# Two-layer decoder on one core: the scores less their maximum in two GpSimd halves, GpSimd's group work behind the shift, agent and fp8 parts later

## The chip, the cores and the metric

The kernel runs on one core of a Trainium2 chip. The metric is the device time of one execution in microseconds; of each kernel several executions are taken and the median stands. The core has five engines that run their own instruction streams side by side and meet through semaphores: TensorE (PE: matmuls and transposes, into PSUM), VectorE (DVE), ScalarE (ACT), GpSimd (POOL) and SyncE (SP), which here only starts transfers.

## The reference

Two decoder layers on x of 32 sequences x 128 tokens x 128 channels, with a context of 120 tokens. Six stages, each followed by a residual sum and a layer norm:

```
x = _layernorm(x + _L0_attn_ref(x, ...))      # A
x = _layernorm(x + _L0_xattn_ref(x, ctx, ...))  # B
x = _layernorm(x + _L0_ffn_ref(x, ...))       # C: 8 experts, top 2
x = _layernorm(x + _L1_attn_ref(x, ...))      # D: "agent"
x = _layernorm(x + _L1_xattn_ref(x, ctx, ...))  # E
x = _layernorm(x + _L1_ffn_ref(x, ...))       # F: fp8 product
```

A is causal attention of 16 heads of 8 channels. Beside the usual softmax over keys it needs column sums of the attention weights of the first 64 queries, scaled by a decay, which weigh keys and values for a linear term:

```
att = jax.nn.softmax(scores, axis=-1)
awc = att.reshape(b, H, r, seg, L) * jnp.exp(index_decays)[None, :, None, :, None]
pcs = awc.sum(axis=-2)
...
w = w / (w.sum(axis=-1, keepdims=True) + NOISE_EPS)
kv = jnp.einsum('bhrs,bshd,bshe->brhde', w, k, v)
```

B and E are cross attention with 16 heads. C runs every expert on every token and weighs the two best. D ("agent") is a chain of eleven small products and two softmaxes per group. F rounds to fp8 by hand and multiplies.

## The kernel before, in words

The 32 sequences are 8 groups of 4. One sequence in stage A, B or E is a *slot*. A written-out plan (`ORDER`, `slots`, lines 43 to 100) gives each slot a step t of 0 to 118; in step t five slots are in work at once, at lags 0 to 4: `f` (lag 0) is projected and split, `g` (lag 1) gets its scores and their maxima, `h` (lag 2) gets the scores again, transposed, shifted by the maximum, and exponentials, `v` (lag 3) is multiplied with the values, `c` (lag 4) finishes what only A has. The expert products of C fill the gaps (`GATES`, `VALUES`). From step 39 on the plan repeats every 12 steps: four A slots, four E slots, four B slots and the experts of one group. In that part A slots of a group have steps 39 to 42, 51 to 54, 63 to 66 and 75 to 78. The group work of C, D and F has due steps: `X`, `Y`, `W` (lines 64 to 67), for instance Y = 45 for group 2 and W = 50 for group 1. `misc_products` (line 70) gives TensorE's products of agent and fp8 a step and one of three places in it (0 in front, 1 behind the second scores, 2 at the end).

Each engine's program is one function `step(t)` that calls its pieces in a fixed order (TensorE line 807, ScalarE 999, GpSimd 1180, VectorE 1558); an engine does nothing out of this order, and a piece waits on semaphores. The chain that the change touches goes like this for a slot:

- TensorE `scores(g, half)` (line 559) makes the scores of two of four column blocks a half; VectorE `scores` (1261) adds the mask into `sc`, and `maxima` (1275) reduces a half to `smax`. One buffer `sc` and two of `smax` serve all slots.
- GpSimd `shift(h)` (1062), in the step behind, turns the maxima into two rows of `split` in four small operations (lines 1069 to 1075), and TensorE `queries_T(h)` (574, matmuls of line 581) transposes them. `scores_T` then makes shifted scores.
- For A alone, GpSimd `first_shift(h)` (1077, operation of line 1083) takes `sc` of the first 64 queries less the maximum into `Pq`, in one operation of 64 partitions x 1024. ScalarE `first_exp` (919) exponentiates it. In the next step TensorE `back_pcs(v)` (627, matmuls of line 637) sums its columns. As `sc` is one buffer, VectorE's `scores` of the next slot wait on `s_first` until `Pq` is done. `Pq` has two buffers, so `first_shift` also waits on `s_pcsT` for `back_pcs` of two slots before.
- VectorE `back_y(v)` (1287, `yo` on line 1303) stands behind `scores(g, 0)` in VectorE's order. TensorE's `back_pcs` and `back_yT` (line 668) wait for it.
- GpSimd `front_split(f)` (1047, lines 1045 to 1060) rounds queries and keys of the new slot into parts; TensorE `scores_split` (532, line 541) transposes them as the first thing of the next step.

GpSimd's order in a step is: shift, first_shift, additions of expert results (`ffn_add`, line 1140), `misc_early` (weights, `ffn_start`, mask parts of E: four operations, lines 1095 to 1101), `back_rstd`, `front_split`, and last `misc_late` (1170): `group_rstd` of C, D and F (line 1111, `grsC`, `grsD`, `grsF`) and the fp8 operations (`fp8_copy`, `fp8_scaled` line 1150, `fp8_round` lines 1156 and 1158). VectorE's order at the end of a step is: the product of place 2 (agent parts 2, 7 and 11, `dacc` on line 1492, or `fp8_finish`, line 1514), `maxima(g, 1)`, expert work, and `misc(t, 2)` with the statistics for `grsD` (`gveD`).

## Time and profile before

| what | value |
|---|---|
| median of 3 runs | 1600.43 us (1589.12 to 1601.9) |
| profiled execution, its own time | 1608.39 us |
| its span, first to last instruction | 1606.6 us |
| busy in the span | PE 1324.0 us (82%), PE weight loads 912.1, DVE 1056.8 (66%), ACT 774.7 (48%), POOL 672.1 (42%) |
| mean granted clock of TensorE | 0.891 of 2.4 GHz |
| stretches of the four repeats with granted clock 0.5, start (us) | 584.7, 632.5, 796.3, 943.1, 973.8, 990.9, 1124.0 (3.4 each), 1154.7 (6.8) |
| DMA | 24.64 MB, 15 GB/s on average |

How to read it: times are counted from the first instruction. A timeline row has start, duration, engine, line of the kernel, operation, what it writes and reads, and the count of instructions merged into it; brackets at its end give the idle time of the engine just ahead of it and what ended that. Rows of the waits have line waited from and for, total us, how many times, and the longest. A row of a stretch has its length and then the busy us (and instructions) of PE, PE weight loads, DVE, ACT, POOL, then the granted clock, DMA share and GB/s; the sum row also has means.

### The profile page before, as it was taken

Reading aid. Unit: us, or ns where it says so; the run is one execution under the profiler, and the core shown is the slowest. Engines: PE = TensorE matmul, PEld = TensorE weight load, DVE = VectorE, ACT = ScalarE, POOL = GpSimd, SP = SyncE. Lnnn points to the kernel's source line nnn. Section 1 sums busy time; section 2 is a strip of 40 time slices with the busy share of each in tenths; the row PEclk is TensorE's granted clock in tenths of the full one; section 3 lists DMA queues with packets and bytes.
Section 4 is the critical chain, followed back from the end, with each engine's and each line's share of the span. In section 5 each row is a group of like instructions: output and inputs, shape, how many; then the busy total and the mean of one; then the engine's idle time right before and its main releaser. Section 6 shows DMA issues by size and latency. Waiting matters only on the chain. (4 is left out here: it accounts for less than half of the span.)

```text
span 1606.6 us, 35841 instructions
## 1 busy us (share of the span) xinstructions
PE 1324.0 (82%) x13578; PEld 912.1 (57%) x13578; DVE 1056.8 (66%) x2600; ACT 774.7 (48%) x1427; POOL 672.1 (42%) x1211
## 2 busy tenths in 40 slices
PE   3868989989988987899878987898878988997674
PEld 1545556656655664566556664566556666665452
DVE  3565566686558775876768775877668766556353
ACT  1423455645545455555555555555455555434131
POOL 3543322432452346433653346333553544343521
PEclk9765599999979999999999999999899998898555
DMA  5100000100000100010000100010000000100000
GB/s 138 44 8 7 8 2 14 33 1 14 1 8 2 33 7 8 8 33 8 1 8 8 33 7 8 8 33 8 1 1 14 20 1 8 26 1 23 10 8 7
DMA packets 43290, 24.64 MB, mean 15 GB/s; under 512 B 23408, under 2 KB 42992, under 8 KB 43120
## 3 DMA queue, kind: packets, MB, share of 16 engines
q1 hardware_dynamic: 40704, 21.43, 5.0%
q8 instruction: 110, 1.80, 0.4%
q10 hardware_dynamic: 2416, 0.91, 0.2%
q14 instruction: 60, 0.49, 0.1%
HBM read 20.24 MB, written 2.10 MB: 14 GB/s over the span
## 5 line engine op out<-in xcount | busy, mean ns | idle before, releaser
L915 ACT ACTIVATE P<-pR 120x512 f32<-120x512 f32 (+1 forms) x384 | 208.4, 595 | 255.8 <-PE pR L601 255.3
L706 PE MATMUL pY<-w,ffn_buf 128*128 128x128 f32 (+1 forms) x1536 | 215.0, 284 | 16.5 <-DVE ffn_buf L1436 16.3
L1282 DVE TENSOR_REDUCE smax<-sc 128x8 f32<-128x960 f32 (+1 forms) x192 | 224.9, 1171 | 4.1 <-DVE dcol L1465 0.4
L1106 POOL TENSOR_TENSOR rstd<-ve,half 128x1 f32<-128x1 f32 x96 | 54.4, 567 | 407.8 <-DVE ve L1360 407.8
L1272 DVE TENSOR_TENSOR sc<-pR,mask 128x480 f32<-128x480 f32 x256 | 155.7, 650 | 90.3 <-PE pR L570 57.3
L706 PEld LDWEIGHTS pY<-w,ffn_buf 128*128 128x128 f32 (+1 forms) x1536 | 191.7, 194 | 30.0 <-issue 22.0
L1045 POOL TENSOR_SCALAR split<-qk 128x128 f16<-128x128 f32 (+1 forms) x288 | 89.2, 334 | 225.9 <-ACT vaug L890 160.9
L1272 DVE TENSOR_TENSOR sc<-pR,causal 128x512 f32<-128x512 f32 x128 | 82.1, 683 | 88.6 <-PE pR L570 51.3
L900 ACT ACTIVATE splitT<-pM 128x1024 f16<-128x1024 f16 x96 | 98.6, 1027 | 79.5 <-PE pM L541 79.0
L615 PE MATMUL pO<-P,vaug 120*32 120x128 f32 (+1 forms) x3072 | 119.9, 304 | 4.6 <-ACT P L915 4.3
L907 ACT ACTIVATE qT<-pM 128x512 f16<-128x512 f16 x96 | 57.3, 597 | 135.6 <-PE pM L581 135.6
L1140 POOL TENSOR_TENSOR acc<-acc,ffn_buf 128x512 f32<-128x512 f32 x64 | 81.2, 1268 | 82.2 <-DVE ffn_buf L1436 80.3
L615 PEld LDWEIGHTS pO<-P,vaug 120*32 120x32 f32 (+1 forms) x3072 | 88.9, 121 | 43.1 <-issue 26.9
L555 PE MATMUL pR<-ident_parts,mp 128*120 128x256 f16 x512 | 96.2, 306 | 18.1 <-DVE sc L1272 16.4
L1448 DVE TENSOR_TENSOR ffn_buf<-pA,ffn_buf 128x512 f32<-128x512 f32 (+1 forms) x122 | 83.6, 686 | 31.9 <-issue 14.3
L965 ACT ACTIVATE ffn_buf<-pA 128x512 f32<-128x512 f32 (+1 forms) x124 | 73.8, 596 | 46.2 <-PE pA L723 44.2
L624 PE MATMUL pO<-ident,oT 128*128 128x128 f32 x384 | 69.4, 308 | 29.9 <-ACT oT L939 29.8
L601 PE MATMUL pR<-qT,splitT 26*120 26x128 f16 (+1 forms) x1536 | 91.7, 241 | 0.0
L601 PEld LDWEIGHTS pR<-qT,splitT 26*120 26x120 f16 (+1 forms) x1536 | 60.3, 128 | 55.2 <-issue 55.2
L570 PEld LDWEIGHTS pR<-splitT 24*128 24x128 f16 x1536 | 48.4, 98 | 75.4 <-issue 64.5
L555 PEld LDWEIGHTS pR<-ident_parts,mp 128*120 128x120 f16 x512 | 65.0, 148 | 44.7 <-DVE sc L1272 30.0
L570 PE MATMUL pR<-splitT 24*128 24x120 f16 (+1 forms) x1536 | 82.5, 228 | 9.0 <-ACT splitT L900 5.6
(263 smaller groups left out, 2934.2 us busy)
## 6 DMA issues: line engine op xcount, KB each, us to landing
mask_twice<-in_mask SPq DMA_DIRECT2D x32, 120.0 KB, 3.1
x0T<-in_xT SPq DMA_DIRECT2D x8, 256.0 KB, 2.7
x<-in_x SPq DMA_DIRECT2D x8, 256.0 KB, 2.8
out<-yout SPq DMA_DIRECT2D x8, 256.0 KB, 2.3
ctxBT<-in_ctxT SPq DMA_DIRECT2D x8, 240.0 KB, 2.7
ctxET<-in_ctxT SPq DMA_DIRECT2D x8, 240.0 KB, 3.3
mask<-in_mask SPq DMA_DIRECT2D x8, 240.0 KB, 2.9
ffn_buf<-in_w SPq DMA_DIRECT2D x1, 1408.0 KB, 7.5
```

The lines of the kernel that those rows point to most:

```text
L555: pe.matmul(r[:, :, SEG * q:SEG * q + SEG], mp0[:, q, :] if st == "B" else mp1[:, n % 2, q, b, :], ident_parts[:].unsqueeze(1).to_broadcas ...
L570: last = pe.matmul(out[:, m * g:m * g + m], splitT[r0:r0 + 24, u % 2, 0, g, :], splitT[r0:r0 + 24, u % 2, 1, g, 0:m], start=True, stop=True)
L601: last = pe.matmul(out[0:m, 128 * g:128 * g + 128], splitT[r0:r0 + 26, u % 2, 1, g, 0:m], qT2[r0:r0 + 26, g, :], start=False, stop=True, s ...
L615: last = pe.matmul(pO[TERM * j:TERM * j + VW, 128 * g:128 * g + 128], vaug[0:m, u % DEEP, NQ * g + j, :], P[0:m, j, g, :], start=True, sto ...
L706: last = pe.matmul(pY[:, 128 * b:128 * b + 128], Hh[0:m, c % 4, 128 * b:128 * b + 128], w2[0:m, e, q, :], start=(q == 0 and b == 0), stop= ...
L900: act.activation(splitT[:, u % 2].rearrange("p r g c -> p (r g c)"), m16, ACT.Copy)\
L915: act.activation(P[0:mw(st), j, :, :], bank_of("T", k, j)[0:mw(st), :].rearrange("p (g c) -> p g c", g=NQ), ACT.Exp).then_inc(s_exp, 1)
L1045: return pool.tensor_scalar(out, in_, 1.0, 1.0, ALU.mult, ALU.mult)
L1140: pool.tensor_tensor(acc[:, n % 2], acc[:, n % 2], yw[:, e % 2], ALU.add).then_inc(s_acc, 1)
L1272: dve.tensor_tensor(sc[:, j, :, 0:m], bank_of("S", k, j)[:, 0:NQ * m].rearrange("p (g c) -> p g c", g=NQ), mask.unsqueeze(1).to_broadcast( ...
L1282: dve.tensor_reduce(smax[:, u % 2, js, :], sc[:, js, :, 0:mw(st)], AX.X, ALU.max).then_inc(s_max, 1)
L1448: dve.tensor_tensor(Hh[0:m, c % 4, :], expert_bank("V", n, c)[0:m, :], G[0:m, c % 4, :], ALU.mult).then_inc(s_h, 1)
```

## The change

`first_shift` becomes two operations of half the columns. The half 0 of a slot runs a step sooner, in the step of its scores, behind GpSimd's `misc_then` and ahead of `back_rstd` and `front_split`, and waits for the first maxima alone; the half 1 runs where the whole was, behind `shift`. `s_first` counts two a slot, and VectorE's `scores` and `maxima` and ScalarE's `first_exp` wait for the counts that belong to it. `misc_late`, the last thing of GpSimd's step t, becomes `misc_first`, behind shift and half in step t + 1. VectorE's product of place 2 goes behind the second maxima and the expert work there. The fp8 transposes of TensorE go from place 0 to place 1 of their step, and the fp8 product goes from place 2 to place 0 of the next step.

```diff
@@ -78,7 +78,7 @@
                              ((y + 3, 0), ("agent", 5, n)), ((y + 3, 1), ("agent", 6, n)), ((y + 3, 2), ("agent", 7, n)),
                              ((y + 4, 1), ("agent", 8, n)), ((y + 5, 0), ("agent", 9, n)),
                              ((y + 5, 1), ("agent", 10, n)), ((y + 5, 2), ("agent", 11, n)),
-                             ((w + 3, 0), ("fp8 xT", 0, n)), ((w + 3, 2), ("fp8 product", 0, n))):
+                             ((w + 3, 1), ("fp8 xT", 0, n)), ((w + 4, 0), ("fp8 product", 0, n))):
             assert place not in misc
             misc[place] = entry
     return misc
@@ -921,7 +921,7 @@
                 if st != "A":
                     return
                 na = n * NB + b
-                act.wait_ge(s_first, na + 1)
+                act.wait_ge(s_first, 2 * na + 2)
                 t = Pq[0:SEG, b % 2].rearrange("p j g c -> p (j g c)")
                 act.activation(t, t, ACT.Exp).then_inc(s_first_exp, 1)
 
@@ -1074,14 +1074,16 @@
                 pool.wait_ge(s_rest, k + 1)
                 pool.tensor_scalar(small, nrest[:], -1.0 / SMALL, None, ALU.mult).then_inc(s_shift, 1)
 
-            def first_shift(slot):
+            def first_shift(slot, half):
 
                 st, b, n, k, u = slot
                 if st != "A":
                     return
+                js = slice(2 * half, 2 * half + 2)
+                pool.wait_ge(s_max, 2 * k + half + 1)
                 reach(pool, s_pcsT, n * NB + b - 1)
-                pool.tensor_tensor(Pq[0:SEG, b % 2], sc[0:SEG, :, :, 0:SEG],
-                                   smax[0:SEG, u % 2].unsqueeze(3).to_broadcast([SEG, NJ, NQ, SEG]), ALU.subtract)\
+                pool.tensor_tensor(Pq[0:SEG, b % 2, js], sc[0:SEG, js, :, 0:SEG],
+                                   smax[0:SEG, u % 2, js].unsqueeze(3).to_broadcast([SEG, 2, NQ, SEG]), ALU.subtract)\
                     .then_inc(s_first, 1)
 
             def mask_parts(n, q):
@@ -1157,7 +1159,17 @@
                 pool.wait_ge(s_fpool, 3 * n + 2)
                 pool.tensor_tensor(fq[:, 2], fq[:, 0], fq[:, 1], ALU.subtract).then_inc(s_fpool, 1)
 
-            def misc_early(t):
+            def misc_first(t):
+
+                for n in range(NG):
+                    if t == Y[n] + 1: group_rstd("C", n)
+                    if t == Y[n] + 6: group_rstd("D", n)
+                    if t == W[n] + 1: fp8_copy(n)
+                    if t == W[n] + 2: fp8_scaled(n)
+                    if t == W[n] + 3: fp8_round(n)
+                    if t == W[n] + 6: group_rstd("F", n)
+
+            def misc_then(t):
 
                 if t == 3: split_weights(w1h, w1l, 0)
                 if t == 7: split_weights(v1h, v1l, 1)
@@ -1167,32 +1179,23 @@
                     if t == IN["E", n] - 3: mask_parts(n, 0)
                     if t == IN["E", n] - 1: mask_parts(n, 1)
 
-            def misc_late(t):
-
-                for n in range(NG):
-                    if t == Y[n]: group_rstd("C", n)
-                    if t == Y[n] + 5: group_rstd("D", n)
-                    if t == W[n]: fp8_copy(n)
-                    if t == W[n] + 1: fp8_scaled(n)
-                    if t == W[n] + 2: fp8_round(n)
-                    if t == W[n] + 5: group_rstd("F", n)
-
             def step(t):
-                f, h, v, c = (slot_at(t - lag) for lag in (0, 2, 3, 4))
+                f, g, h, v, c = (slot_at(t - lag) for lag in (0, 1, 2, 3, 4))
                 gates, vals, rest = GATES.get(t), VALUES.get(t), VALUES.get(t - 1)
                 alone = None if gates else vals
                 if h: shift(h)
-                if h: first_shift(h)
+                if h: first_shift(h, 1)
                 ffn_add(VALUES.get(t - 2), 3)
                 if GATES.get(t - 1): ffn_add(rest, 0)
+                misc_first(t)
                 ffn_add(rest, 1)
-                misc_early(t)
+                misc_then(t)
                 ffn_add(alone, 0)
+                if g: first_shift(g, 0)
                 if v and v[0] != "A": back_rstd(v)
                 if f: front_split(f)
                 ffn_add(rest, 2)
                 if c and c[0] == "A": back_rstd(c)
-                misc_late(t)
 
             program(step)
 
@@ -1268,7 +1271,7 @@
                 for j in (2 * half, 2 * half + 1):
                     dve.wait_ge(s_score, 4 * k + (j + 1))
                     reach(dve, s_max, 2 * k - 1 + half)
-                    reach(dve, s_first, a_slots(k))
+                    reach(dve, s_first, 2 * a_slots(k) - 1 + half)
                     dve.tensor_tensor(sc[:, j, :, 0:m], bank_of("S", k, j)[:, 0:NQ * m].rearrange("p (g c) -> p g c", g=NQ),
                                       mask.unsqueeze(1).to_broadcast([128, NQ, m]), ALU.add).then_inc(s_masked, 1)
 
@@ -1278,7 +1281,7 @@
                 js = slice(2 * half, 2 * half + 2)
                 dve.wait_ge(s_masked, 4 * k + 2 * half + 2)
                 reach(dve, s_shift, k - 1)
-                reach(dve, s_first, a_slots(k - 1))
+                reach(dve, s_first, 2 * a_slots(k - 1))
                 dve.tensor_reduce(smax[:, u % 2, js, :], sc[:, js, :, 0:mw(st)], AX.X, ALU.max).then_inc(s_max, 1)
 
             def oview():
@@ -1588,10 +1591,10 @@
                 expert_weigh(rest, 3)
                 expert_weigh(alone, 1)
                 expert_hidden(joined, 2)
-                misc_product(t, 2)
                 if g: maxima(g, 1)
                 expert_weigh(joined, 0)
                 expert_hidden(joined, 3)
+                misc_product(t, 2)
                 misc(t, 2)
 
             dve.wait_ge(s_setup_pool, 1)
```

## Rows read from the trace of the kernel before

**Rows 1.** Page, busy time of the engines:

```profile
PE 1324.0 (82%) x13578; PEld 912.1 (57%) x13578; DVE 1056.8 (66%) x2600; ACT 774.7 (48%) x1427; POOL 672.1 (42%) x1211
```

**Rows 2.** Busy time by stretches: sum of four repeats (577 to 1300), two stretches of one:

```profile
sum 723.00, PE 615.35 PEld 423.95 DVE 524.17 ACT 387.80 POOL 336.84; mean PE 153.84 PEld 105.99 DVE 131.04 ACT 96.95 POOL 84.21
...
757.00:769.00 12.00, 9.65 (x109) 6.69 (x110) 10.53 (x32) 5.12 (x11) 3.69 (x7) 1.00 0.01 2
...
802.50:819.00 16.50, 12.00 (x155) 7.74 (x156) 9.47 (x19) 11.10 (x20) 12.41 (x16) 1.00 0.06 18
```

**Rows 3.** Waits of TensorE from 757 to 938 us:

```profile
PE pO L637 <- DVE yo L1303: 5.4, 4, 3.5
...
PE pM L581 <- POOL split L1075: 3.5, 2, 2.4
```

**Rows 4.** Timeline of TensorE:

```profile
31.97 1.04 PE L541 MATMUL pM<-ident,split 128*128 128x128 f16 x8 [2.00 <-POOL split L1060]
...
445.19 0.61 PE L581 MATMUL pM<-ident,split 128*128 128x128 f16 x4 [1.28 <-POOL split L1075]
...
449.78 1.08 PE L637 MATMUL pO<-Pq,carry_w 128*32 128x64 f32 x32 [2.70 <-DVE yo L1303]
...
764.08 0.40 PE L581 MATMUL pM<-ident,split 128*128 128x128 f16 x4 [2.35 <-POOL split L1075]
...
790.54 0.40 PE L581 MATMUL pM<-ident,split 128*128 128x128 f16 x4 [1.11 <-POOL split L1075]
...
794.51 0.30 PE L668 MATMUL pO<-ident,yo 128*128 128x128 f32 x1 [2.24 <-DVE yo L1303]
...
811.63 0.65 PE L637 MATMUL pO<-Pq,carry_w 128*32 128x64 f32 x32 [3.53 <-DVE yo L1303]
...
818.92 0.62 PE L541 MATMUL pM<-ident,split 128*128 128x128 f16 x8
...
823.13 0.39 PE L732 MATMUL pA<-gTh,v1h 128*128 128x512 f16 x1 [1.17 <-DVE ffn_buf L1448]
...
835.22 0.62 PE L541 MATMUL pM<-ident,split 128*128 128x128 f16 x8
```

**Rows 5.** Timeline of VectorE, steps 50 to 55:

```profile
758.00 1.13 DVE L1492 SCALAR_TENSOR_TENSOR dacc<-pR,dcol,xc 128x128 f32<-128x128 f32 x4 [1.15 <-PE pR L743]
...
792.59 1.29 DVE L1272 TENSOR_TENSOR sc<-pR,causal 128x512 f32<-128x512 f32 x2 [3.31 <-POOL Pq L1083]
...
802.40 1.13 DVE L1518 SCALAR_TENSOR_TENSOR facc<-pR,fsc,bias 128x128 f32<-128x128 f32 x4
...
804.29 1.22 DVE L1282 TENSOR_REDUCE smax<-sc 128x8 f32<-128x1024 f32 x1
...
821.03 1.32 DVE L1328 TENSOR_SCALAR rsum<-rsum,mix 64x16 f32<-64x16 f32 x1
```

**Rows 6.** Timeline of GpSimd, steps 52 to 55:

```profile
787.89 1.27 POOL L1158 TENSOR_TENSOR fq<-fq 128x512 f32<-128x512 f32 x1
...
805.60 0.34 POOL L1069 TENSOR_SCALAR split<-smax 128x16 f16<-128x16 f32 x1 [3.20 <-DVE smax L1282]
...
834.28 0.42 POOL L1060 TENSOR_TENSOR split<-qk,split 128x128 f16<-128x128 f32 x1
```

**Rows 7.** Single lines: count, ns min/median/max, first and last start:

```profile
L1083 POOL TENSOR_TENSOR Pq<-sc,smax x32: 1892/1894/1897, 34.2 to 1199.8; 64x1024 f32<-64x1024 f32 x32
...
L1150 POOL TENSOR_TENSOR fq<-xf,fsc x8: 1035/1039/1042, 593.7 to 1590.7; 128x512 f32<-128x512 f32 x8
...
L1328 DVE TENSOR_SCALAR rsum<-rsum,mix x32: 233/235/1644, 59.9 to 1230.9; 64x16 f32<-64x16 f32 x32
```

**Rows 8.** Stretches at half clock: the eight summed, two more summed, a long one:

```profile
sum 30.60, PE 29.88 PEld 16.43 DVE 16.33 ACT 9.01 POOL 7.21; mean PE 3.73 PEld 2.05 DVE 2.04 ACT 1.13 POOL 0.90
...
sum 17.10, PE 13.91 PEld 9.22 DVE 9.39 ACT 4.54 POOL 10.65; mean PE 6.95 PEld 4.61 DVE 4.69 ACT 2.27 POOL 5.33
...
89.80:202.40 112.60, 91.28 (x757) 59.63 (x756) 64.11 (x131) 41.61 (x79) 41.65 (x81) 0.50 0.03 8
```

## The prediction

> **What bounds the kernel now.** First the page's busy row: TensorE works 1324.0 us, 82% of the span, more than any other engine [rows 1], so what has to be found is what stops it. Then the table by stretches: from 577 us on the plan repeats every twelve steps, and four repeats fill 723 us with TensorE busy 153.8 us in each, so about 27 us of a repeat are waits of TensorE [rows 2]. I take one repeat, 757 to 938 us (steps 51 to 62), and read its waits: the longest are 5.4 us for VectorE's `yo` ahead of `back_pcs` and 3.5 us for GpSimd's shift ahead of `queries_T` [rows 3]. Then the timeline of TensorE says where they lie: 2.35 us on the shift in step 51 (764.08), 1.11 us on the shift and 2.24 us on `yo` in step 53 (790.54, 794.51), 3.53 us on `yo` in step 54 (811.63), 1.17 us on VectorE's `expert_hidden` in step 55 (823.13) [rows 4]. The timelines of VectorE and GpSimd say what is behind each [rows 5, 6]: in step 51 `grsD` runs ahead of the shift; in step 53 the second rounding operation of `fp8_round` ends at 789.16 and the shift only then starts; in steps 53 and 54 the scores of VectorE wait 3.3 us for `Pq`, and `yo` stands behind those scores. So TensorE waits at the end of a chain maxima, shift, `Pq`, scores, `yo`, and all three parts of the change touch that chain.
>
> **First half of Pq a step sooner.** The one operation of 64x1024 takes 1.894 us, 32 times. No 64x512 of this kind is in the trace; its cost lies between half of that, 0.95, and more than half. The nearest row, `fp8_scaled`, has the same 512 elements a partition and also a broadcast operand: 1.039 us [rows 7]. I take 1.04, so the pair costs 2.08, 0.19 more in each of 32 steps, on GpSimd. What was between the maxima and VectorE's next scores was shift and whole `Pq`; now those scores wait for a half that is done a step before.
>
> Step 53. VectorE is free for the scores 3.3 us before it starts them at 792.59 [rows 5], and TensorE's score products lie before that. So `yo` comes 3.3 us earlier, and `back_yT`, at 794.51 now, goes at about 791.15: 3.36 sooner. In it are the four transposes of `fp8_xT`, which come back later in the step, while the four products of `fp8_product` leave it for the next; I set the two equal. Step 53 gains 3.35 us. Its wait on the shift has to be gone for that: `fp8_round` (two operations of some 1.27) now runs behind shift and half, so the shift starts behind `ffn_add`, 2.6 us earlier, against 1.11 wanted.
>
> Step 54. `fp8_finish` leaves the place ahead of the second maxima: from 802.40 to 804.29, 1.9 us [rows 5]. The shift, at 805.60 [rows 6], therefore starts 1.9 us sooner. `yo` no longer waits for `Pq`, and `back_pcs` could go 3.1 us sooner (3.53 less some 0.4, an estimate, for `fp8_product`). But GpSimd is full here: from 805.60 to TensorE's transposes at 818.92 it runs shift, `Pq`, `ffn_add`, the four mask operations and `front_split`, 13.3 us; it is busy 12.4 of 16.5 us there, and 3.2 of the rest lie ahead of the shift, so there is no pause [rows 2, 6]. With the halves it is 13.5. It starts 1.9 sooner, so the transposes at 818.92 come 1.8 sooner, not 3.1 [rows 4, 6]. I take 1.8; 3.1 is what it gives if GpSimd keeps up.
>
> Step 55. `rsum`'s last operation, 0.235 us as a rule, took 1.32 there and 1.644 at most [rows 5, 7]; `Pq` runs at that time; with a half it is held some 0.3 instead of 1.1, and the 1.17 us wait of TensorE behind it shrinks by 0.75. But the half for the next slot now stands ahead of `front_split`, which ends at 834.70 for transposes at 835.22, 0.5 us of cover [rows 4, 6]. 834.70 less 0.75 plus 1.04 is 835.0: 0.2 us gained.
>
> The Trainium skill, SBUF — State Buffer, section "Who interferes with whom", says that VectorE and GpSimd share one pair of ports, held for a whole instruction, and that it catches single-input VectorE operations in their doubled mode and those with two inputs in SBUF. The `rsum` row agrees, 0.235 against 1.644 us. The rule also speaks against the change: the new half falls where VectorE adds `bias` to `res`, both in SBUF, in the sixteen A steps with a B slot three behind; held each time for 1.04 us that is 17 us, and the sum would be 27 instead of 44. Since neither half nor that meeting is in the trace, it stays in the range.
>
> The half waits for two things more on GpSimd's queue: the first maxima of its own slot, and `back_pcs` of two slots before in the same step. Behind it are `back_rstd` and `front_split`. In step 54 GpSimd comes to the half only behind the mask operations, some 3 us after both; elsewhere `back_pcs` stands behind `yo` and the maxima end last. If that cover were gone, `front_split` would be late: that is the slower rival.
>
> **Group work behind the shift.** In step 51 the shift starts behind `grsD`, which waits for VectorE's statistics. With the shift first, and with agent part 11 behind the maxima, TensorE would not wait its 2.35 us; but VectorE is then last: from 757 to 769 us it is busy 10.5 of 12, and 1.15 of the rest is its wait for agent's product ahead of the maxima [rows 2, 5]. That is what it gains, as the maxima now fill it. I take 1.05 (bounds 0 and 2.35). The moved operations come later by shift and half, 2.5 us at most; their readers stand behind VectorE's next scores and `yo`, which come no sooner than the shift's end. Without that cover it is one wait of up to 1 us for each of eight groups.
>
> **Agent parts 2 and 7** go behind the maxima too; what reads them stands behind `queries_T` of the next step, which needs those maxima: nothing. `fp8_xT` and `fp8_product` only change places in TensorE's order.
>
> **Sum.** A repeat gains 1.05 + 3.35 + 1.8 + 0.2 = 6.4, four of them 25.6. The same two waits stand once more at 445.19 and 449.78, 1.28 and 2.70: 4.0 [rows 4]. In step 1 the half stands ahead of a `front_split` that TensorE already waits for (31.97) [rows 4]: 1 us lost. After 1300 us I count nothing. That makes 28.6.
>
> **The clock.** Eight stretches between 577 and 1300 us, 30.6 us together, have a granted clock of 0.5 (1.2 GHz), with TensorE busy 29.9 of them; two more, 17.1 us with 13.9 busy, lie at 444 to 472 us [rows 8]. The rest of those repeats has 2.4 GHz. They begin within some six us behind waits that go: 584.7, 943.1 and 1124.0 behind that on the shift in step 51's place, 632.5 and 990.9 behind those on `yo` in step 54's place, 796.3, 973.8 and 1154.7 behind those of step 53, so I let them go with the waits: half of 29.9, 15 us. The other two, 7 us, I keep for the low end. Bounds: 0 and 22. The Trainium skill, TensorE: Matmul & The Clock Gate, section "A second HAM failure mode: psum-queue depth-cycling", has the engine swing between the levels where it idles briefly and often; these rows agree, and by that rule the 15 us are part of the gain.
>
> 28.6 + 15 = 43.6. The profiled execution took 1608.39 us (span 1606.6), 8 above the median of the three runs, 1600.43, which themselves spread over 13. Own time would be 1565; from the median I say **1557 us**.
>
> **Rivals.** (1) *Only the waits of steps 51 and 53 go, the clock stays.* 4 x 4.4 + 1 = 19: 1581. For it: VectorE is busy 131 of 181 us in a repeat and takes over as last in 51; against it: its pause in step 54 goes as well. (2) *The waits move to TensorE's transposes for `front_split`,* and what is left is within 1%, say 1592. For it: step 54, where GpSimd has no pause; against it: it is the only such step in a repeat. (3) *Slower: the queue of GpSimd.* The half stands ahead of `front_split` in 32 A steps and holds it until the first maxima are done. It decides where maxima, 1.04 of the half and 1.8 of the splits end after TensorE comes to its transposes, and the cover that can be seen is 0.5 us (step 55). If it decides everywhere, 32 x 1.04 = 33 is lost, the waits on `yo` turn into waits on the split, and of the gains only some 8 stay: 25 slower, 1625. Against it: only steps 54 and 55 of a repeat have GpSimd that near to TensorE [rows 4, 6]. (4) *Better: the long stretch at half clock,* 89.8 to 202.4 us with TensorE busy 91.3 [rows 8], rises sooner because less waiting lies ahead of it: 45 us at most, half of that taken, 1535.
>
> **Chances.** Forecast 0.59 (its own range 1540 to 1572), (1) 0.20, (2) 0.09, (3) 0.04, (4) 0.08. A measurement tells about 1% from no change, 16 us. Faster by over 1%: 0.59 + 0.20 + 0.08 = 0.87; within 1%: 0.09; slower: 0.04. The range, 1530 to 1586, holds forecast, (1) and most of (4); the port rule's 17 us and the clock's 0 to 22 lie in it.
>
> **What would show it.** VectorE's wait for `Pq` and TensorE's waits of over 2 us on `yo` and on the shift gone in the four repeats, each 172 to 175 us instead of 181; the half at about 1.04 us; a new or longer wait on `front_split` in step 55 of each repeat, about 1.3 us; VectorE last in step 51; full clock from 577 to 1300 us. Wrong would be: waits on `front_split` in most A steps (3), a repeat of 176 us or more with the half-clock stretches still there (1), or `res` with `bias` at over 1 us (the ports).

## The result, and the profile after

The changed kernel took 1540.97 us (median of 4 runs, 1537.3 to 1544.01) against 1601.16 for the kernel before beside it (4 runs): a ratio of 0.9625, 95% interval 0.9553 to 0.9698. The prediction was 1557, with a range from 1530 to 1586. The profiled execution took 1538.93 us, its span is 1537.1, and the mean granted clock 0.921.

The busy row of the page, which answers to [rows 1]:

```profile
PE 1285.7 (84%) x13578; PEld 890.9 (58%) x13578; DVE 1054.3 (69%) x2600; ACT 774.3 (50%) x1427; POOL 678.1 (44%) x1243
```

TensorE issues the same 13578 matmuls in 38.3 us less of busy time (1324.0 to 1285.7), and its mean granted clock rose from 0.891 to 0.921: that part of the gain is clock. The span is 69.5 us shorter, so the other 31.2 are waits. GpSimd has 32 operations and 6.0 us more. Three stretches of the changed kernel, up to the first transposes of step 39, from there to step 87 (the four repeats) and the rest; columns as in [rows 2], the granted clock third from the end:

```profile
0.00:557.20 557.20, 458.88 (x4800) 309.63 (x4800) 360.72 (x867) 275.79 (x505) 223.29 (x436) 0.90 0.09 23
557.20:1249.10 691.90, 607.29 (x6818) 422.84 (x6816) 529.41 (x1292) 387.43 (x713) 341.24 (x625) 0.99 0.05 12
1249.10:1537.10 288.00, 219.50 (x1965) 158.43 (x1962) 164.18 (x443) 111.12 (x210) 113.55 (x183) 0.79 0.05 12
```

The same cut of the execution before has lengths of 577.8, 724.0 and 304.8 us with TensorE busy 476.7, 616.4 and 230.9. Waits (length less busy) and clock (busy) therefore fell by 2.8 and 17.8, by 23.0 and 9.1, and by 5.4 and 11.4 us. The four repeats, each cut at its first transposes, last 173.3, 171.0, 170.7 and 176.9 us instead of 180.0, 177.7, 181.1 and 185.2.

Inside a repeat, three of TensorE's longer waits in steps 51 to 62 (line waited from and for, total us, times, longest), which answer to [rows 3]:

```profile
PE pA L732 <- DVE ffn_buf L1451: 3.4, 3, 1.3
...
PE pM L541 <- POOL split L1060: 2.6, 5, 1.0
...
PE pO L637 <- DVE yo L1306: 2.1, 4, 0.8
```

The 5.4 us on `yo` ahead of line 637 (`back_pcs`) are 2.1, the 3.5 us on the shift (line 581) are no longer among the waits. Among the longest left are the one on `expert_hidden` (line 732) and the one of the transposes of `front_split` (line 541), which grew from 0.9 to 2.6 us. TensorE's timeline of these steps, for [rows 4]; the rows of line 541 are where steps 53, 54, 55 and 56 begin:

```profile
736.97 0.30 PE L668 MATMUL pO<-ident,yo 128*128 128x128 f32 x1 [0.47 <-DVE yo L1306]
...
757.49 0.62 PE L541 MATMUL pM<-ident,split 128*128 128x128 f16 x8 [0.18 <-POOL split L1060]
...
770.11 0.62 PE L541 MATMUL pM<-ident,split 128*128 128x128 f16 x8
...
784.71 0.62 PE L541 MATMUL pM<-ident,split 128*128 128x128 f16 x8 [0.99 <-POOL split L1060]
...
789.02 0.39 PE L732 MATMUL pA<-gTh,v1h 128*128 128x512 f16 x1 [1.27 <-DVE ffn_buf L1451]
...
801.65 0.62 PE L541 MATMUL pM<-ident,split 128*128 128x128 f16 x8 [0.48 <-POOL split L1060]
```

From row to row, step 53 now lasts 12.6 us, step 54 14.6 and step 55 16.9. VectorE's and GpSimd's rows in the same place, for [rows 5, 6]:

```profile
773.54 1.29 DVE L1275 TENSOR_TENSOR sc<-pR,causal 128x512 f32<-128x512 f32 x2 [2.16 <-PE pR L570]
...
786.81 1.43 DVE L1331 TENSOR_SCALAR rsum<-rsum,mix 64x16 f32<-64x16 f32 x1
```

```profile
771.21 0.35 POOL L1069 TENSOR_SCALAR split<-smax 128x16 f16<-128x16 f32 x1 [1.20 <-DVE smax L1285]
...
775.04 1.82 POOL L1097 TENSOR_SCALAR mp<-mask_twice 128x480 f16<-128x480 f32 x1
...
781.69 1.04 POOL L1085 TENSOR_TENSOR Pq<-sc,smax 64x512 f32<-64x512 f32 x1
...
784.22 0.43 POOL L1060 TENSOR_TENSOR split<-qk,split 128x128 f16<-128x128 f32 x1
...
786.06 1.04 POOL L1085 TENSOR_TENSOR Pq<-sc,smax 64x512 f32<-64x512 f32 x1
787.06 1.15 POOL L1126 TENSOR_TENSOR gTl<-gT,gTh 128x512 f16<-128x512 f32 x1
```

VectorE's scores wait for TensorE now, not for `Pq`. In step 54 GpSimd goes from 771.21 to 784.65 without a pause, through shift, half 1, `ffn_add`, the four mask operations, half 0 and `front_split`, and TensorE waits 0.99 us for it at 784.71. In step 55 VectorE's last operation of `rsum` takes 1.43 us, across the end of half 1 and to the end of the operation behind it. Single lines, for [rows 7] (count, ns min/median/max):

```profile
L1085 POOL TENSOR_TENSOR Pq<-sc,smax x64: 1032/1036/1045, 30.3 to 1146.9; 64x512 f32<-64x512 f32 x64
...
L1331 DVE TENSOR_SCALAR rsum<-rsum,mix x32: 234/1078/2048, 60.5 to 1178.2; 64x16 f32<-64x16 f32 x32
...
L1357 DVE TENSOR_TENSOR res<-res,bias x32: 291/292/294, 115.1 to 1290.0; 128x128 f32<-128x128 f32 x32
```

The half costs 1.036 us, as taken (1.04). But the median of `rsum`'s operation rose from 0.235 to 1.078 us, while `bias` plus `res` (line 1357) stayed at 0.292.

### The profile page after: what moved, and what is told of

The parts are those of the page before. It is cut to its first block and busy times, and to the rows that moved or that the text cites. A ratio compares the mean times of both kernels' runs of the same rounds, so it can differ in the third digit from the quotient of the medians.

```text
span 1537.1 us, 35931 instructions
## 1 busy us (share of the span) xinstructions
PE 1285.7 (84%) x13578; PEld 890.9 (58%) x13578; DVE 1054.3 (69%) x2600; ACT 774.3 (50%) x1427; POOL 678.1 (44%) x1243
## 5 line engine op out<-in xcount | busy, mean ns | idle before, releaser
L706 PE MATMUL pY<-w,ffn_buf 128*128 128x128 f32 (+1 forms) x1536 | 212.7, 282 | 11.6 <-DVE ffn_buf L1439 11.5
L1451 DVE TENSOR_TENSOR ffn_buf<-pA,ffn_buf 128x512 f32<-128x512 f32 (+1 forms) x122 | 83.6, 685 | 45.2 <-PE pA L734 29.8
L555 PE MATMUL pR<-ident_parts,mp 128*120 128x256 f16 x512 | 92.3, 297 | 20.6 <-DVE sc L1275 19.0
L541 PE MATMUL pM<-ident,split 128*128 128x128 f16 x768 | 65.4, 234 | 33.8 <-POOL split L1060 33.7
L1085 POOL TENSOR_TENSOR Pq<-sc,smax 64x512 f32<-64x512 f32 x64 | 66.3, 1036 | 59.3 <-DVE smax L1285 56.7
```

Of the source, the lines that this page charges most:

```text
L555: pe.matmul(r[:, :, SEG * q:SEG * q + SEG], mp0[:, q, :] if st == "B" else mp1[:, n % 2, q, b, :], ident_parts[:].unsqueeze(1).to_broadcas ...
L706: last = pe.matmul(pY[:, 128 * b:128 * b + 128], Hh[0:m, c % 4, 128 * b:128 * b + 128], w2[0:m, e, q, :], start=(q == 0 and b == 0), stop= ...
L1451: dve.tensor_tensor(Hh[0:m, c % 4, :], expert_bank("V", n, c)[0:m, :], G[0:m, c % 4, :], ALU.mult).then_inc(s_h, 1)
```

## The experiments

For each kernel: median, ratio to the kernel before on the same chip with its 95% interval (that of split_and_rsum leaves out its longest run, 1529.81; the median of its other five is 1515.94), and of its profiled execution the length of the four repeats, TensorE's busy time in them, the difference of these two (waits), and the time there at half clock (1.2 GHz).

| kernel | median us | ratio (interval) | repeats | busy | waits | half clock |
|---|---|---|---|---|---|---|
| before | 1601.16 | 1 | 724.0 | 616.4 | 107.6 | 30.6 |
| before_again | 1599.22 | 1.0005 (0.9975 to 1.0035) | 724.1 | 616.2 | 107.9 | 30.6 |
| halves_only | 1593.37 | 0.9964 (0.9941 to 0.9987) | 712.3 | 615.8 | 96.5 | 30.6 |
| whole_moved | 1546.57 | 0.9667 (0.9641 to 0.9693) | 688.9 | 603.8 | 85.1 | 3.4 |
| changed | 1540.97 | 0.9625 (0.9553 to 0.9698) | 691.9 | 607.3 | 84.6 | 10.2 |
| after_again | 1547.10 | 0.9647 (0.9608 to 0.9685) | 691.9 | 607.4 | 84.5 | 10.2 |
| product_ahead | 1565.38 | 0.9784 (0.9743 to 0.9826) | 700.4 | 611.6 | 88.8 | 17.0 |
| group_last | 1554.89 | 0.9704 (0.9655 to 0.9754) | 696.7 | 610.2 | 86.5 | 17.0 |
| fp8_places_before | 1554.68 | 0.9716 (0.9677 to 0.9755) | 699.4 | 610.1 | 89.3 | 17.0 |
| mask_sooner | 1559.82 | 0.9736 (0.9696 to 0.9776) | 705.3 | 609.5 | 95.8 | 27.3 |
| half_behind_split | 1527.44 | 0.9549 (0.9525 to 0.9573) | 686.0 | 608.3 | 77.7 | 13.6 |
| no_rsum_scale | 1523.00 | 0.9520 (0.9478 to 0.9562) | 680.9 | 605.2 | 75.7 | 6.8 |
| split_and_rsum | 1520.46 | 0.9477 (0.9428 to 0.9525) | 671.7 | 601.8 | 69.9 | 0 |
| split_in_pieces | 1525.01 | 0.9532 (0.9501 to 0.9563) | 674.2 | 603.2 | 71.0 | 3.4 |

Lengths of the steps of a repeat in us, from the first transposes of line 541 to the next, the shortest of the four repeats without half clock in it or in the step ahead (where there is none, without half clock in it; a star where that fails too):

| kernel | 51 | 52 | 53 | 54 | 55 | 56 | 57 |
|---|---|---|---|---|---|---|---|
| before | 14.4 | 13.2 | 16.0 | 16.4 | 16.3 | 15.4 | 15.4 |
| halves_only | 14.4 | 14.0 | 13.6 | 16.5 | 17.3 | 15.0 | 15.4 |
| whole_moved | 13.2 | 13.3 | 13.5 | 14.4 | 16.3 | 15.4 | 15.4 |
| changed | 13.2 | 13.5 | 12.6 | 14.6 | 16.9 | 15.0 | 15.4 |
| product_ahead | 14.6 | 13.5 | 12.6 | 14.6 | 16.9 | 15.0 | 15.4 |
| group_last | 13.4 | 14.0 | 13.2 | 14.6 | 16.9 | 15.0 | 15.4 |
| fp8_places_before | 13.2 | 13.5 | 13.5* | 15.1 | 16.9 | 15.0 | 15.3 |
| mask_sooner | 13.8 | 13.3 | 12.6 | 13.5 | 17.3 | 15.0 | 15.3 |
| half_behind_split | 13.2 | 13.3 | 12.7 | 13.6 | 15.2 | 15.4 | 15.4 |
| no_rsum_scale | 13.2 | 13.5 | 12.6 | 14.6 | 15.6 | 15.0 | 14.2 |
| split_and_rsum | 13.2 | 13.3 | 12.6 | 13.6 | 15.1 | 15.4 | 14.2 |

**The kernel before once more** (no edit).

> The kernel before, unchanged, to see how much of the clock is a matter of the execution. If the half-clock stretches belong to the program's waits: the same program shows them in nearly the same places again (the long one from 90 to 202 us, those at 444 and 465, six or more of the eight of 577 to 1300), TensorE busy 1324 us within 8, time 1590 to 1612. If they belong to the execution: other places, TensorE busy differing by 15 us or more, and the long stretch shorter or gone; then part of the 38 us by which TensorE's busy time fell with the change (1324.0 to 1285.7) is not the change's.

The same cut of this execution as above, and last the stretch in which the first execution had one long half-clock stretch [rows 8]:

```profile
0.00:574.00 574.00, 468.47 (x4799) 315.37 (x4800) 365.36 (x866) 276.06 (x505) 221.30 (x421) 0.88 0.08 22
574.00:1298.10 724.10, 616.20 (x6818) 424.72 (x6816) 524.94 (x1290) 387.06 (x713) 336.77 (x604) 0.98 0.05 12
1298.10:1602.80 304.70, 230.93 (x1965) 165.51 (x1963) 167.97 (x445) 111.42 (x210) 114.53 (x186) 0.75 0.04 11
89.40:202.00 112.60, 86.28 (x824) 55.99 (x823) 69.17 (x145) 45.87 (x88) 41.68 (x82) 0.64 0.03 8
```

The outcome lies between the two. The repeats are the same to 0.2 us, and so is everything behind them, with 30.6 us at half clock in the repeats both times and the stretches of 444 to 472 us back at 441.0 and 461.5. But the long stretch broke up after 54.6 us: clock 0.64 and busy 86.28 instead of 91.28 there, 1315.6 in all. So some 8 of the 38 us of clock come and go without the change.

**The halves alone, and everything but the halves.** The first is the kernel before with the split of `first_shift`, the second the changed kernel with one whole operation behind the shift. Only the calls are shown; the body of `first_shift` and the counts that wait for it follow them:

```diff
 halves_only
-                if h: first_shift(h)
+                if h: first_shift(h, 1)
...
+                if g: first_shift(g, 0)
 whole_moved
-                if h: first_shift(h, 1)
+                if h: first_shift(h)
...
-                if g: first_shift(g, 0)
```

> The kernel before with the two halves alone; GpSimd's group work, VectorE's product of place 2 and the fp8 places stay. Theory from the order of GpSimd: VectorE's wait for Pq goes, but in step 51 (2.4 us) and step 53 (1.1 us) the shift stays behind GpSimd's group work, and in step 54 GpSimd is full and TensorE comes to its transposes no sooner. A repeat gains 2.2 to 2.5 us of waits, all of it in step 53; with 2.7 at the wait on yo at 449.8 that is 12, and with 5 to 10 of clock 1580 to 1590. Rival, the wait for Pq is what bound the repeats: the halves bring most of the 6 us of waits a repeat, 1555 to 1565.

> The changed kernel with the one whole operation for Pq, behind the shift as before; the group work behind the shift, VectorE's product behind the second maxima and the fp8 places stay changed. Theory: the wait on the shift in step 51 goes (1.2 to 1.7), in step 53 the shift and with it Pq come 2.6 sooner, so 2.5 of the 3.4 go, in step 54 shift and Pq come 1.9 sooner: 5.5 us of waits a repeat, 22 in four, and the clock's part with them, 1550 to 1560; VectorE still waits for Pq, 0.7 to 1.4 us in steps 53 and 54. Rival, Pq bound: VectorE's waits for Pq stay near 3.3 and the time is 1585 or more.

TensorE's timeline of halves_only in steps 51 to 54:

```profile
752.30 0.40 PE L581 MATMUL pM<-ident,split 128*128 128x128 f16 x4 [2.36 <-POOL split L1075]
...
774.17 1.13 PE L706 MATMUL pY<-w,ffn_buf 128*128 128x128 f32 x8 [2.09 <-DVE ffn_buf L1439]
...
781.17 0.40 PE L581 MATMUL pM<-ident,split 128*128 128x128 f16 x4 [1.12 <-POOL split L1075]
...
797.59 1.08 PE L637 MATMUL pO<-Pq,carry_w 128*32 128x64 f32 x32 [2.32 <-DVE yo L1306]
```

The wait on the shift in step 51 stays (2.36 us) and step 54 is as long as before: as the order of GpSimd had it. Step 53 gains 2.4 us, the wait of 1.12 on the shift stays, as expected. But 0.8 is lost in step 52 and 1.0 in step 55, and the clock gives nothing in the repeats, so only 0.36% is left: 1593.37 us, 3 above the expected range. VectorE's rows in steps 52 and 55 and GpSimd's half in step 52 show the first two:

```profile
771.64 1.04 DVE L1357 TENSOR_TENSOR res<-res,bias 128x128 f32<-128x128 f32 x1
...
808.25 1.77 DVE L1331 TENSOR_SCALAR rsum<-rsum,mix 64x16 f32<-64x16 f32 x1
```

```profile
771.49 1.03 POOL L1085 TENSOR_TENSOR Pq<-sc,smax 64x512 f32<-64x512 f32 x1 [0.32 <-DVE smax L1285]
```

The addition of `bias` lies beside the half and takes 1.04 us instead of 0.29, in each of the four repeats; `rsum` takes 1.77 in this one and 1.42 to 1.43 in the other three. whole_moved came out as its theory had it in the waits, 22.5 us gone for 22 expected, and at 1546.57 us 3 below the expected range. But VectorE still waits for `Pq`, 0.74 us in step 53 as expected and 3.33 in step 54, far more:

```profile
764.14 1.29 DVE L1272 TENSOR_TENSOR sc<-pR,causal 128x512 f32<-128x512 f32 x2 [0.74 <-POOL Pq L1083]
...
777.62 1.29 DVE L1272 TENSOR_TENSOR sc<-pR,causal 128x512 f32<-128x512 f32 x2 [3.33 <-POOL Pq L1083]
```

Step 54 is 2.0 us shorter than before all the same (16.4 to 14.4), so what TensorE's time hung on there was not VectorE's wait for `Pq`, and the rival fails. The two parts don't add up: on top of the others the halves take 0.5 us of waits from the four repeats, and the intervals of the two ratios overlap. By the steps they gain 0.9 in step 53 and 0.4 in step 56 there and lose 0.2, 0.2 and 0.6 in steps 52, 54 and 55.

**Half 0 behind front_split.**

```diff
-                if g: first_shift(g, 0)
                 if v and v[0] != "A": back_rstd(v)
                 if f: front_split(f)
+                if g: first_shift(g, 0)
                 ffn_add(rest, 2)
```

> The changed kernel with half 0 behind front_split instead of ahead of it. Theory, that the half holds front_split where GpSimd is full: TensorE's wait on front_split falls from 33.7 us to about 24 (in each repeat 1.0 us in the step from 54 to 55 and 0.5 in the next go, and some 3 us before 560 us), GpSimd's half comes 1.8 us later and nobody waits for it, so 5 to 9 us less than the changed kernel: ratio to it 0.994 to 0.997. Rival: the wait only moves, to VectorE's expert_hidden behind rsum in step 55, and the time is that of the changed kernel within 0.2%. Second rival: VectorE's next scores wait for the later half, and it is slower by up to 1%.

TensorE's waits over the whole span, first in the changed kernel and then here, and the line of `rsum` here:

```profile
PE pM L541 <- POOL split L1060: 33.7, 42, 3.2
...
PE pA L732 <- DVE ffn_buf L1451: 20.1, 20, 1.6
```

```profile
PE pM L541 <- POOL split L1060: 23.6, 29, 2.7
...
PE pA L732 <- DVE ffn_buf L1451: 12.1, 14, 1.1
```

```profile
L1331 DVE TENSOR_SCALAR rsum<-rsum,mix x32: 233/234/1252, 58.2 to 1165.8; 64x16 f32<-64x16 f32 x32
```

The wait on the splits went from 33.7 to 23.6 us, and nobody waits for the later half. Beyond that, TensorE comes to step 55 a us sooner, so `rsum` starts ahead of half 1: its median is 0.234 us again, and the wait on `expert_hidden` falls from 20.1 to 12.1. The first rival had that link, with the wrong sign. With 12 to 16 us less than the changed kernel by the ratios, the gain is above the 5 to 9 expected; 6.9 of it are waits in the repeats.

**The mask operations one and two steps sooner.**

```diff
-                    if t == IN["E", n] - 3: mask_parts(n, 0)
-                    if t == IN["E", n] - 1: mask_parts(n, 1)
+                    if t == IN["E", n] - 4: mask_parts(n, 0)
+                    if t == IN["E", n] - 3: mask_parts(n, 1)
```

> The changed kernel with the mask parts of E one step sooner (first four operations) and two steps sooner (second four), so that step 54 of each repeat has none. Theory, that the mask parts fill GpSimd in step 54: TensorE's wait of 1.0 us on front_split in the next step goes in every repeat, step 54 is 0.5 to 1 us shorter, rsum meets other GpSimd work or none; 6 to 14 us less than the changed kernel, near half_behind_split's 1527. Rival, that half 0 itself holds front_split by what it waits for (maxima, back_pcs): the wait of 1.0 us stays and the time is that of the changed kernel within 3 us.

The steps bear out the theory, the time does not: 1559.82 us, 13 more than after_again on the same chip. Step 54 is 13.5 us instead of 14.6 and the wait on the splits behind it is gone: the mask operations were what filled GpSimd. But 1.0 us of it is lost again in each repeat: `rsum` now starts a little sooner in half 1 and is held for 1.80 us, which makes step 55 0.4 longer, and step 51 is 0.6 longer. The rest comes once: in step 83 GpSimd waits for the mask's transfer, which SyncE starts no sooner than before, and TensorE waits 14.0 us behind it. VectorE in step 55; SyncE's issue of the transfer for step 83 (3.2 us to landing, by the page of the profile); GpSimd there, in a row that does not name the transfer, which `mask_parts` waits for in the code:

```profile
790.40 1.80 DVE L1331 TENSOR_SCALAR rsum<-rsum,mix 64x16 f32<-64x16 f32 x1
```

```profile
1209.02 2.96 SPq L440 DMA_DIRECT2D mask_twice<-in_mask  x4
```

```profile
1214.25 1.82 POOL L1097 TENSOR_SCALAR mp<-mask_twice 128x480 f16<-128x480 f32 x1 [16.30 <-issue]
```

**rsum without its last operation, alone and with the half behind front_split, and that with the weights' subtraction in four pieces.** The reciprocal of 1 - mix is worked out once at the start:

```diff
-                dve.tensor_scalar(rsum[SEG:128, :], pB[SEG:128, 128:128 + H], EPS, None, ALU.add)\
+                dve.tensor_scalar(rsum[SEG:128, :], pB[SEG:128, 128:128 + H], EPS, mix[SEG:128, 3:4], ALU.add, ALU.mult)\
...
-                dve.tensor_scalar(rsum[SEG:128, :], rsum[SEG:128, :], mix[SEG:128, 3:4], None, ALU.mult)\
-                    .then_inc(s_lin_ev, 1)
 split_in_pieces
+                for i in range(4):
+                    last = pool.tensor_tensor(flat(lo)[:, i * c:i * c + c], t[:, i * c:i * c + c],
+                                              flat(hi)[:, i * c:i * c + c], ALU.subtract)
```

> The changed kernel without the last operation of rsum (line 1331): the sum is multiplied by the reciprocal factor in the operation that reads PSUM, ahead of the reciprocal, the same value in one operation less. Theory, that GpSimd holds this operation (median 1.08 us instead of 0.235) and that TensorE waits for what stands behind it: the 32 operations, 27 us of VectorE's time, go, TensorE's wait of line 732 falls from 20.1 us to 12 to 14, and the time by 6 to 9 us. Rival: the hold passes to the next operation of VectorE, or another wait takes its place, and the time is that of the changed kernel within 2 us.

> Half 0 behind front_split and rsum without its last operation, together. In half_behind_split rsum was already held in few places (median 0.234 us, 13.4 us in all, of which 7.5 are the operations themselves), so I expect 1 to 4 us less than 1527. Rival, the two gains add up: 1519 to 1521.

> split_and_rsum with GpSimd's two long subtractions for the weights (5.5 us each, line 1122) cut into four operations each. Theory: in six of eight profiles with a whole subtraction and rsum's last operation VectorE's add of ylin to yo at about 100 us is held for 4.1 us by v1l, in the others it just slips in ahead of it, and this is what spreads the runs of one kernel over 10 to 24 us. In pieces it is held 1.5 us at most: the step there is always 13 to 14 us instead of 18.6, the runs lie within 10 us, and the median is at the fast end of split_and_rsum, 1506 to 1513. Rival: the spread is of the clock's own and stays, with a median of 1516 to 1521.

TensorE's wait on `expert_hidden` in no_rsum_scale:

```profile
PE pA L732 <- DVE ffn_buf L1449: 5.9, 8, 1.0
```

From 20.1 to 5.9 us: the held operation was in TensorE's way, in step 55 (16.9 to 15.6) and in step 57 (15.4 to 14.2). The gain, 24 us against after_again on the same chip, is more than twice what was expected; of the 29.8 us between the two profiled executions (spans 1548.2 and 1518.4) 18.2 are waits and 11.6 clock. Only 8.8 of the waits lie in the repeats. Another 4.2 are a single wait of TensorE on `yo` near 100 us, 5.29 us in after_again and 1.06 here (the last section tells of it), so part of the surplus may not be the edit's. Together with the half behind `front_split` another 5.8 us of waits go from the repeats and the whole of their half clock. That is the fastest kernel of the study, 1520.46 us, 26.6 below after_again on its chip. It lies 2.5 us below the expected 1523 to 1526 and within the rival's 1519 to 1521; but the rival added up a gain of 6 to 9 us where 24 was measured, and 24 and 12 to 16 do not add up to 26.6. Its runs spread from 1506 to 1530, so its lead over no_rsum_scale is not shown.

In pieces, the spread shrank to 1521.7 to 1528.5, as expected, but the median, 1525.01, is above both the 1506 to 1513 of the theory and the rival's 1516 to 1521: GpSimd's rounding operation ahead of the pieces (`v1h`, 2.54 us) holds VectorE's norm `xa` for 2.70 us, step 7 is 16.0 us, and `yo` still takes 1.53 (VectorE's timeline):

```profile
94.90 2.70 DVE L1377 TENSOR_SCALAR xa<-res,mv,rstd 128x128 f32<-128x128 f32 x1
...
99.21 1.53 DVE L1346 TENSOR_TENSOR yo<-yo,ylin 64x128 f32<-64x128 f32 x1
```

The expectation spoke of six of eight profiles in which `v1l` holds `yo`; it is seven of eight.

**The other three parts, each undone alone in the changed kernel.** VectorE's product of place 2 ahead of the second maxima; GpSimd's group work last in the step; the fp8 products in their old places:

```diff
 product_ahead
+                misc_product(t, 2)
                 if g: maxima(g, 1)
...
-                misc_product(t, 2)
 group_last
-                misc_first(t)
...
+                misc_late(t)
 fp8_places_before
-                             ((w + 3, 1), ("fp8 xT", 0, n)), ((w + 4, 0), ("fp8 product", 0, n))):
+                             ((w + 3, 0), ("fp8 xT", 0, n)), ((w + 3, 2), ("fp8 product", 0, n))):
```

> The changed kernel with VectorE's product of place 2 (agent parts 2, 7, 11 and fp8_finish) ahead of the second maxima again, all else as changed. Theory: in step 51 the maxima stand behind agent part 11 and TensorE waits for the shift again, 1.2 us or more; in step 54 fp8_finish is 1.9 us ahead of the maxima and GpSimd, full there, brings the transposes 1.9 us later. A repeat loses 3.0 to 3.6 us of waits, four 12 to 14, and 2 to 4 at 430 to 460 us; 14 to 22 with the clock's part: ratio to before 0.972 to 0.978. Rival, GpSimd's group work alone held the shift: it loses at most 4 us.

> The changed kernel with GpSimd's group work as the last thing of a step again, all else as changed. Theory: in step 51 the shift stands behind grsD, whose statistics VectorE now takes behind the maxima, so TensorE waits 2.4 us or more for the shift; in step 53 the shift starts behind fp8_round and TensorE waits 1.1 us for it. A repeat loses 2.3 to 3.5 us of waits, four 9 to 14: ratio 0.970 to 0.977. Rival, the halves and VectorE's product alone made the gain: it loses at most 4 us.

> The changed kernel with the fp8 transposes and the fp8 product of TensorE in their old places. Theory, as counted: they only change places, no wait of TensorE changes by over 0.3 us a repeat, and the time is that of the changed kernel, 1537 to 1550. Rival: in step 53 the four transposes at the front wait for fp8_round, which now runs behind shift and half, 1 us or more a repeat, so 4 to 8 us are lost.

TensorE's timeline of each, in this order:

```profile
751.19 0.30 PE L668 MATMUL pO<-ident,yo 128*128 128x128 f32 x1 [2.01 <-DVE yo L1306]
```

```profile
743.76 0.40 PE L581 MATMUL pM<-ident,split 128*128 128x128 f16 x4 [1.42 <-POOL split L1075]
...
763.96 1.13 PE L706 MATMUL pY<-w,ffn_buf 128*128 128x128 f32 x8 [2.10 <-DVE ffn_buf L1439]
```

```profile
765.84 1.09 PE L786 MATMUL pR<-ident,fq 128*128 128x128 f32 x4 [2.13 <-POOL fq L1160]
```

product_ahead: step 51 is 1.4 us longer, by a wait on `yo` instead of one on the shift; step 54 is as changed, since `fp8_finish` left place 2 with the change of the fp8 places, not with VectorE's order. That is 4.2 us of waits in the repeats, of 12 to 14 expected, but 22 to 25 us of time by the ratios. Its profiled execution has 12.9 us more of TensorE's busy time than after_again's; 8.8 of these lie ahead of the repeats, where the two executions of the kernel before differ by 8.2 as well, so how much of the loss is the edit's stays open. group_last: the wait on the shift in step 51 is 1.42 us, step 51 only 0.2 longer, step 52 0.5 (there the half holds `bias` plus `res`, 1.04 us), step 53 0.6. By the waits of the repeats (1.9 us) the rival is right, by the ratios 9 to 13 us are lost, as the theory had it, though the intervals overlap. fp8_places_before: the rival holds in its mechanism, with 4.7 us of waits in the repeats; the transposes wait up to 2.13 us for `fp8_round`, with `fp8_finish` back in its old place step 54 is 0.5 longer, and by the ratios 11 to 15 us are lost, more than the rival's 4 to 8.

**The changed kernel once more** (no edit).

> The changed kernel once more, as the measure of the three runs beside it. If its gain in clock belongs to the program: at most four half-clock stretches between 557 and 1250 us, none near 430 to 460 us, some 39 us at the end instead of 51; time 1537 to 1545. If it belonged to the execution, these would differ by tens of us.

The same cut as for the first execution:

```profile
0.00:562.20 562.20, 459.31 (x4799) 311.19 (x4800) 364.46 (x867) 275.38 (x505) 223.37 (x436) 0.90 0.09 23
562.20:1254.10 691.90, 607.35 (x6819) 422.96 (x6818) 529.54 (x1292) 387.41 (x713) 341.19 (x625) 0.99 0.05 12
1254.10:1548.20 294.10, 228.66 (x1965) 164.56 (x1962) 164.41 (x443) 111.44 (x210) 113.52 (x183) 0.75 0.05 11
```

The four repeats together agree within 0.1 us in length and in TensorE's busy time; the median, 1547.10, is 2 us above the expected range. Between this execution and before_again lie 54.6 us, 34.3 of waits (287.2 to 252.9) and 20.3 of clock: 9.2 ahead of the repeats, 8.9 in them, 2.3 behind them. Of the 38 us of clock about 20 thus came in the second pair too. At the end, the 39 us at half clock did not come back: it has one stretch of 133.7 us.

## Why the prediction came out as it did

The time was 16 us below the forecast, inside the range, for a sum of 43.6 us that measured 69.5 in the first pair of profiled executions and 54.6 in the second. The waits were sized well in sum, 31.2 and 34.3 us for 28.6, though some misses cancel there; the clock was not, and one step went the other way. Of the four repeats, predicted at 172 to 175 us each, one lies in that range, two below it and one above.

*Step 51*, 1.05 predicted: 1.2 (14.4 to 13.2), and the waits left inside it are on VectorE (0.47 us on `yo` at 736.97, 0.48 on its scores at 742.77); the transposes that end it wait another 0.42 us for `front_split`. VectorE's product gives it; the group work moves that step by 0.2 only (group_last).

*Step 53*, 3.35 predicted: 3.4 (16.0 to 12.6). It takes both parts: the halves alone give 2.4, all but the halves 2.5, so with the rest in place the halves add only 0.9. "I set the two equal", of the fp8 transposes and the product, holds only with the transposes moved: left in front they wait for `fp8_round` (fp8_places_before).

*Step 54*, 1.8 predicted because GpSimd is full, 3.1 if it keeps up (a start 1.9 sooner less 0.19 for the pair is 1.7, so the sum is a tenth high): 1.8 measured, 2.0 with the whole operation, and with the mask operations elsewhere or the half behind the splits 2.8 to 2.9. That the mask operations are the limit is shown; what they hide is lost elsewhere in mask_sooner.

*Step 55*, 0.2 predicted as a gain: 0.6 lost. This is the step that failed, and it makes 2.4 us lost in the four repeats for 0.8 gained. The prediction let `rsum`'s hold shrink to 0.3 us since it would meet a half instead of the whole; but the operation behind the half, `gTl`, went ahead of it, so it is held 1.43 us. The wait on `front_split` predicted behind step 54 came: 0.99 us for 1.3. no_rsum_scale shows what the hold costs here: 1.3 us a repeat in step 55, 1.2 in step 57.

*Steps 52 and 56* were not in the sum: 0.3 lost, 0.4 gained. The four repeats gave 23.0 us of waits for 25.6.

*The waits at 445 and 450 us*, 4.0, *and step 1*, minus 1: 2.8 of waits ahead of step 39 for 3.0, and 2.6 in the second pair. That the total fits is luck. Step 30, which holds the two waits, gained 2.6 and step 1 lost 1.2, but step 27 gained 2.1 that nobody counted, and in the first pair alone the wait on `yo` near 100 us fell from 5.29 to 1.06 us (after_again has it whole), which small losses in other steps offset. *After 1300 us*, 0: 5.4 of waits (8.3 in the second pair), half of it a wait of line 706 on VectorE in step 97 that went from 3.8 to 1.0 us; that was missed.

*The clock*, 15 us: 38.3 in the first pair, 20.3 in the second. The 15 were meant for the repeats alone, and there only 9.1 and 8.9 came, as 10.2 of the 30.6 us at half clock stayed; the two stretches at 444 to 472 us, which the prediction kept out, went in both executions (7.6 us of busy time between steps 28 and 32). Of the rest ahead of step 39, before_again shows 8.2 us without any change, and of the 11.4 behind step 87 after_again keeps 2.3. The Trainium skill, TensorE: Matmul & The Clock Gate, section "A second HAM failure mode: psum-queue depth-cycling", has the engine swing where it idles often and briefly. The table bears the direction out (107.6 us of waits with 30.6 at half clock, 69.9 with none), but not as a proportion: halves_only lost 11 us of waits and no half clock, whole_moved 22.5 and nearly all of it.

*The ports.* The prediction weighed 17 us for `bias` and `res` held beside the half. In the changed kernel that never happens (0.291 to 0.294 us, 32 times); in halves_only and group_last it does, four times, at 1.04 us. Once each it does in product_ahead and mask_sooner. So the operation was as long as predicted, 1.04 us or 0.75 more than alone, but in four places at most of the sixteen counted, and where depends on how the half falls: with the half at 753.96 us of the changed kernel the addition, at 753.59, is just past. It lies there beside the last 0.4 us of a mask operation of GpSimd (line 1103, 751.99 to 753.98) and is not held by it, in each of the four repeats.

*The rivals.* (1) fails: the wait of step 54 went as well. (2) holds for that step alone, as its own text said. (3) fails: the half does wait for its maxima on GpSimd's queue (56.7 us in 15 waits), but TensorE's wait on the splits grew by 10.7 us, not 33. (4) came, but is not shown to be the change's: in before_again too some 31 of the 112.6 us of the long stretch run at full clock.

## What to carry to other kernels

Look for the step in which the engine that gets new work has no pause: there the new operation's place in the queue decides, and here moving half 0 behind `front_split`, which TensorE awaits, turned a part worth almost nothing (0.5 us of waits in the repeats) into one worth 12 us or more. Gains of parts that shorten the same chain don't add up: of the waits in the four repeats the reordering takes 22.5 us by itself, the halves 11.1, both together 23.0. When an operation on GpSimd is cut or moved, list the small VectorE operations that run beside it and what GpSimd has next; removing one such operation of 0.235 us took 8.8 us of waits from the four repeats of the changed kernel.

## What the runs showed of the hardware that was not expected

Which of two GpSimd operations in a row lets VectorE's small `rsum` operation through goes, in these runs, with how long the first still has to run. In halves_only, mask_sooner, after_again and the changed kernel, where `rsum` starts 0.28 to 0.9 us before the half's end and another operation on two tensors follows, it is done only when that second one is (1.42 to 2.05 us); where it starts 1.04 or more before the end, as in [rows 5] and 1.08 us in step 56 of the changed kernel, it gets in between the two. With 0.25 us left ahead of the same second operation (whole_moved, 180.29 us) it took 0.29 us and was not held by the second. The Trainium skill, SBUF — State Buffer, section "Who interferes with whom", says that whoever issues first gets the shared ports for the whole instruction and that the other is blocked; these rows agree in that `rsum` stands still while GpSimd's operations run. In step 32 of the changed kernel the record of `rsum` begins at 459.44 us, 0.04 ahead of the half's, and it is held to the half's end all the same (1.12 us); the records do not tell which of the two was issued first.

One GpSimd operation can spread the runs of a whole kernel. `v1l` (5.5 us, once, near 100 us) holds VectorE's addition of `ylin` to `yo` for 4.12 us instead of 0.29, and TensorE waits 5.3 us for it:

```profile
103.67 4.12 DVE L1344 TENSOR_TENSOR yo<-yo,ylin 64x128 f32<-64x128 f32 x1
```

In the first profile of the changed kernel it slipped in ahead at 97.98 (1.06 us), and steps 7 to 14 took 105.3 us instead of 110.0 in after_again. With the subtraction cut in four the six runs lie within 7 us, those of after_again and split_and_rsum within 12 and 24; that each run's place hangs on this hold is argued, not shown, and only the profiled execution of each kernel can be looked into. Why the end of the span shows 39, 51 or 134 us in one piece at half clock in different executions of nearly the same program is open.
